# Attention outputs turned by VectorE in 32 by 32 blocks instead of by TensorE

**Profile.** How to read it: one execution, slowest core, us unless ns; L and a number is a source line. 1 busy time by engine, 2 the same in 40 slices (tenths; PEclk the granted TensorE clock), 3 DMA queues, 4 the chain that set the end, 5 groups by cost and what they waited for, 6 DMA issues and landing times.

```text
span 1147.9 us, 38350 instructions
## 1 busy us (share of the span) xinstructions
PE 1085.5 (95%) x16320; PEld 586.5 (51%) x16320; DVE 836.5 (73%) x2250; ACT 766.0 (67%) x1583; POOL 193.6 (17%) x351
## 2 busy tenths in 40 slices
PE   6588999999999999999989989999999999999978
PEld 5343555554555454544555645574555554454445
DVE  3789877978779898872667777798877988887020
ACT  5356775578764778777774577547876477877941
POOL 4342211112010112100241051111211001110020
PEclk9799999999999999999999999999999999999999
DMA  9600040104000004000122204000400000000000
GB/s 273 96 4 2 22 51 2 40 3 71 2 3 11 31 3 67 6 2 3 40 43 30 90 10 63 3 21 3 65 8 3 11 13 3 2 3 2 3 20 19
DMA packets 32379, 32.79 MB, mean 29 GB/s; under 512 B 4560, under 2 KB 31440, under 8 KB 32208
## 3 DMA queue, kind: packets, MB, share of 16 engines
q1 hardware_dynamic: 31664, 29.81, 13.4%
q10 hardware_dynamic: 544, 0.53, 0.1%
HBM read 10.10 MB, written 4.19 MB: 12 GB/s over the span
## 4 chain that ended last, share of the span: by engine, by line
PE 78%; ACT 11%; DVE 3%; issue 2%; POOL 1%; POOLq 0%; DVEq 0%; ACTq 0%
PE psum L1085 46%; PE psum L1124 19%; ACT probs L902 7%; PE psum L1091 4%; PE psum L1092 3%; PE psum L1093 3%; ACT xn L910 1%; DVE row_max L970 1%; PE psum L1191 1%; ACT hT L939 1%; PE psum L1173 1%; ACT h_part L942 1%; ACT o_sb L917 1%; DVE scratch L975 1%; PE psum L1195 1%
## 5 line engine op out<-in xcount | busy, mean ns | idle before, releaser
L902 ACT ACTIVATE probs<-psum 128x512 f32<-128x512 f32 (+3 forms) x1280 | 597.9, 540 | 258.2 <-PE psum L1085 254.7
L970 DVE TENSOR_REDUCE row_max<-psum 128x1 f32<-128x512 f32 x768 | 500.2, 684 | 71.7 <-PE psum L1085 68.7
L1085 PE MATMUL psum<-k_stack,q_stack 96*32 96x512 bf16 (+3 forms) x5120 | 403.5, 351 | 6.1 <-DVE rest L1048 2.1
L1085 PE MATMUL psum<-q_stack,k_stack 98*32 98x512 bf16 (+3 forms) x5120 | 390.6, 349 | 10.5 <-issue 5.5
L1124 PE MATMUL psum<-probs,values 128*32 128x512 f32 (+3 forms) x2560 | 295.8, 532 | 13.8 <-POOL probs L872 6.0
L975 DVE CUSTOM_DVE_ANT_0 scratch<-psum,causal 128x128 bf16<-128x128 f32 (+3 forms) x512 | 241.8, 483 | 63.0 <-issue 48.4
L1085 PEld LDWEIGHTS psum<-k_stack,q_stack 96*32 96x32 bf16 x5120 | 146.9, 96 | 191.2 <-issue 54.9
L872 POOL TENSOR_SCALAR_AFFINE_SELECT probs<-probs 128x256 f32<-128x256 f32 x256 | 103.3, 408 | 761.5 <-ACT probs L902 759.6
L1085 PEld LDWEIGHTS psum<-q_stack,k_stack 98*32 98x32 bf16 x5120 | 147.4, 96 | 161.1 <-issue 36.8
L1085 PE MATMUL psum<-wdown_g,relu 128*32 128x256 f32 x2048 | 131.8, 379 | 0.0
L1124 PEld LDWEIGHTS psum<-probs,values 128*32 128x32 f32 x2560 | 77.6, 110 | 65.4 <-ACT o_sb L917 13.5
(11 more groups left out here) (88 smaller groups left out, 596.8 us busy)
## 6 DMA issues: line engine op xcount, KB each, us to landing
q_stack<-part SPq DMA_DIRECT2D x96, 128.0 KB, 4.7
xs<-x SPq DMA_DIRECT2D x8, 512.0 KB, 3.8
out<-xs SPq DMA_DIRECT2D x16, 256.0 KB, 2.1
k_stack<-part SPq DMA_DIRECT2D x48, 64.0 KB, 3.3
wdown_g<-w_down SPq DMA_DIRECT2D x2, 1024.0 KB, 9.9
relu<-w_mod SPq DMA_DIRECT2D x1, 1024.0 KB, 7.8
probs<-w_up SPq DMA_DIRECT2D x1, 1024.0 KB, 10.4
relu<-w_mod ACTq DMA_DIRECT2D x1, 512.0 KB, 5.6
```

The source lines that it names most:

```text
L902: nc.scalar.activation(probs[:, u % PROBS, h, first:], psum[:, bank_of[step], first:], ACT.Exp, scale=SCALE).then_inc(s_exp, 1)
L970: nc.vector.tensor_reduce(to, psum[:, bank, :], AX_X, ALU.max).then_inc(s_max_free, 1)
L1085: last = nc.tensor.matmul(to[slices(t, VW)], w[:, slices(t, VW)], moving, start=start, stop=stop, skip_group_check=True)
```

**Old kernel.**

- median of 3 runs: 1150.5 us (1148.92 to 1150.96)
- profiled execution: 1149.57 us, span 1147.9 us
- TensorE busy: 1085.5 us (95%), 16320 matmuls
- VectorE busy: 836.5 us (73%)
- ScalarE busy: 766.0 us (67%)
- chain that ended last: TensorE 78%, ScalarE 11%, VectorE 3%

**Task.**

```python
h = _layernorm(x) * (1 + ca) + sa
q = (h @ wq.T).reshape(b, s, NKV, GS, HD)      # NKV = 4 groups of GS = 4 heads, HD = 16
k = (h @ wk.T).reshape(b, s, NKV, HD); v = (h @ wv.T).reshape(b, s, NKV, HD)
att = jnp.where(causal, -jnp.inf, jnp.einsum('bsgmd,btgd->bgmst', q, k) / HD ** 0.5)
ctx = jnp.einsum('bgmst,btgd->bsgmd', jax.nn.softmax(att), v).reshape(b, s, DIM)
x = x + ga * (ctx @ wo.T)
h = _layernorm(x) * (1 + cb) + sb
x = x + gb * (relu(h @ W1 + b1) @ W2 + b2)
```

**Modification.** VectorE's transposition turns each 32 by 32 block of a tile by itself. The four heads' outputs lie in four strips of 32 rows, so VectorE turns the PSUM bank in blocks into `o_tok`, takes the reciprocals of the sums, scales into `ctx_tok`, and after every second round turns the block tile back into `ctxT`. The `oT` and `ctxT` fills, ScalarE's two copies and their semaphores are gone. The rows of `wo` are put into the matching order on the host. The first value product of the next round waits for the first of the VectorE instructions instead of for ScalarE's copy. In the host-side model the last value product of a round no longer waits for the `oT` of the round before. Ten pieces of the MLP's second product, not eight, are kept for the end of the kernel.

```diff
+KEPT = 10
         if kind == "values":
-            if j == tiles_of(c) - 1 and (c, g) != (0, 0):
-                when.append(self.get("oT", GROUPS * c + g - 1))
...
+        elif kind == "turn":
+            _, c, g = step
+            self.done[("o", GROUPS * c + g)] = self.on_dve(CHUNK, ready)
+            self.on_dve(CHUNK // 2, self.dve + DVE_LATENCY)
+            if g % DH:
+                self.done[("ctxT", c, g // DH)] = self.on_dve(CHUNK, self.dve + DVE_LATENCY)
...
-            pieces += [("fill", "oT", pc, pg, 0)]
+            pieces += [("turn", pc, pg)]
...
-                pieces += fill("ctxT", before, DH) + fill("wo", before, CT // 2)
+                pieces += fill("wo", before, CT // 2)
...
-                pieces += fill("down", before, CT // 2)[:2 * MT if c < last else MT]
+                pieces += fill("down", before, CT // 2)[:2 * MT if c < last else 2 * MT - KEPT]
...
-    kept = fill("down", last - 1, CT // 2)[MT:]
-    steps = [("fill", "oT", *rounds[-1], 0)] + kept[:2] + fill("ctxT", last, DH) + kept[2:3] + fill("wo", last, CT // 2)
-    steps += stats("ln2", last) + stats("xn2", last) + kept[3:] + fill("hT", last, DH)
+    kept = fill("down", last - 1, CT // 2)[-KEPT:]
+    steps = [("turn", *rounds[-1])] + kept[:KEPT // 2] + fill("wo", last, CT // 2)
+    steps += stats("ln2", last) + stats("xn2", last) + kept[KEPT // 2:] + fill("hT", last, DH)
...
         # ScalarE
-                elif round_ends(step):
-                    act.wait_ge(s_pv, rounds.at(step))
-                    nc.scalar.activation(o_sb[:], psum[:, OUT_BANK, :], ACT.Copy).then_inc(s_o, 1)
-                elif what == "ctxT":
-                    nc.scalar.activation(ctxT[:, n, :], src, ACT.Copy).then_inc(done, 1)
...
         # VectorE
+                elif kind == "turn":
+                    _, c, g = step
+                    wait_past(dve, s_turn, turn_at(c, g, 0))
+                    dve.wait_ge(s_pv, GROUPS * c + g + 1)
+                    nc.vector.transpose(o_tok[:].rearrange("p b v -> p (b v)"), psum[:, OUT_BANK, :]).then_inc(s_turn, 1)
+                    dve.wait_ge(s_turn, turn_at(c, g, 1))
+                    nc.vector.reciprocal(inv_sum[:], o_tok[:, :, HD]).then_inc(s_turn, 1)
+                    dve.wait_ge(s_turn, turn_at(c, g, 2))
+                    nc.vector.tensor_tensor(ctx_tok[:, :, g % DH, :], o_tok[:, :, 0:HD],
+                                            inv_sum[:].unsqueeze(2).to_broadcast([P, CHUNK // VW, HD]),
+                                            ALU.mult).then_inc(s_turn, 1)
+                    if g % DH:
+                        if c:
+                            wait_filled(dve, fill_end("wo", c - 1, CT // 2 - 1))
+                        dve.wait_ge(s_turn, turn_at(c, g, 3))
+                        nc.vector.transpose(ctxT[:, g // DH, :],
+                                            ctx_tok[:].rearrange("p b s d -> p (b s d)")).then_inc(s_turn, 1)
-                elif what == "oT":
-                    o = shape_oT(bank)
-                    nc.vector.reciprocal(inv_sum[:], o[:, :, :, HD]).then_inc(s_inv, 1)
-                    nc.vector.tensor_tensor(ctx_tok[:, :, n, :].rearrange("p i (m d) -> p i m d", m=GH), ...)
...
         # TensorE, first value product of a round
-                            pe.wait_ge(s_o, GROUPS * c + g)
+                            pe.wait_ge(s_turn, turn_at(*before_round(c, g), 1))
...
         # TensorE
-                elif what == "oT":
-                    pe.wait_ge(s_o, GROUPS * c + n + 1)
-                    for i in range(CT):
-                        last = nc.tensor.transpose(to[:, slices(i)], o_sb[:, slices(i)], ident[:])
-                elif what == "ctxT":
-                    wait_drained(pe, "oT", c, GROUPS - 1)
-                    for i in range(CT):
-                        last = nc.tensor.transpose(to[:, slices(i)], ctx_tok[:, i]...[:, slices(n)], ident[:])
                 elif what == "wo":
-                            wait_drained(pe, "ctxT", c, k)
+                            pe.wait_ge(s_turn, turn_at(c, DH * k + 1, 4))
...
+    w_o = np.asarray(L0_attn_wo).T.reshape(DH, DH, GH, HD, D).transpose(0, 2, 1, 3, 4).reshape(D, D)
```

More of the change, by code:

```diff
@@ L189, in ready @@
             return max(self.get("neg"), self.frees[-RING], min(self.free.values()))
+        if kind == "turn":
+            return self.get("summed", GROUPS * step[1] + step[2])
         if kind == "ln2":
@@ L208, in ready @@
             when.append(self.get("vT", c))
-        elif what == "oT":
-            when.append(self.get("o", GROUPS * c + n))
-        elif what == "ctxT":
-            when.append(self.get("oT", GROUPS * c + GROUPS - 1))
         elif what == "wo":
@@ L268, in take @@
             if j == tiles_of(c) - 1:
-                self.done[("o", GROUPS * c + g)] = self.on_act(CHUNK, done)
+                self.done[("summed", GROUPS * c + g)] = done
         elif kind == "max":
@@ L322, in take @@
                 bank = self.done[("v", c)] = self.on_dve(CHUNK // 2, done)
-            elif what == "oT":
-                bank = self.done[("oT", GROUPS * c + n)] = self.on_dve(300, self.on_dve(110, done))
-            elif what in ("ctxT", "up"):
-                bank = self.done[("ctxT" if what == "ctxT" else "relu", c, n)] = self.on_act(1.1 * CHUNK, done)
+            elif what == "up":
+                bank = self.done[("relu", c, n)] = self.on_act(1.1 * CHUNK, done)
             elif what in ("wo", "down"):
@@ L548, in adaln_block @@
     vTs = tally(lambda s: ends(s) and s[1] == "kv")
-    oTs = tally(lambda s: ends(s) and s[1] == "oT")
+    turned = Tally(plan, lambda s: 3 + s[2] % DH if s[0] == "turn" else 0)
     biases = tally(lambda s: last_tile(s, "xn2"))
@@ L609, in adaln_block @@
         probs = sb("probs", [P, PROBS, GH, CHUNK])
-        o_sb = sb("o_sb", [P, CHUNK])
-        inv_sum = sb("inv_sum", [P, CT, GH])
-        ctx_tok = sb("ctx_tok", [P, CT, GROUPS, GH * HD])
+        inv_sum = sb("inv_sum", [P, CHUNK // VW])
+        o_tok = sb("o_tok", [P, CHUNK // VW, VW])
+        ctx_tok = sb("ctx_tok", [P, CHUNK // VW, DH, HD])
         ctxT = sb("ctxT", [P, DH, CHUNK])
@@ L643, in adaln_block @@
         s_pv = sem("values_done")
-        s_o = sem("o_copied")
         s_const = sem("constants_ready")
@@ L670, in adaln_block @@
         s_apart = sem("waits_standing_alone")
-        s_inv = sem("inv_sum_ready")
+        s_turn = sem("outputs_turned")
         def unit_columns(c, j):
@@ L686, in fill_end, with before_round, turn_at @@
             return ("fill", what, c, n, PIECES.get(what, 1) - 1)
-        def shape_oT(bank):
-            return psum[:, bank, :].rearrange("p (i m v) -> p i m v", i=CT, m=GH)
+        def before_round(c, g):
+            return (c, g - 1) if g else (c - 1, GROUPS - 1)
+        def turn_at(c, g, plus):
+            return turned.at(("turn", c, g), plus - 3 - g % DH)
         def wait_past(eng, semaphore, value):
@@ L948, in _ @@
                     split_high(step, DH)
-                elif what == "ctxT":
-                    wait_filled(act, step)
-                    nc.scalar.activation(ctxT[:, n, :], src, ACT.Copy).then_inc(done, 1)
                 elif what == "gate":
@@ L1054, in _ @@
                                           .rearrange("p (t g d) -> p t g d", t=CT, g=GROUPS)).then_inc(done, 1)
-                elif what == "oT":
-                    o = shape_oT(bank)
-                    wait_filled(dve, step)
-                    nc.vector.reciprocal(inv_sum[:], o[:, :, :, HD]).then_inc(s_inv, 1)
[L1059 to L1063, removed]
                 elif what in ("xT", "hT"):
@@ L1187, in _ @@
                                       ident[0:GROUPS * HD, 0:GROUPS * HD])
-                elif what == "oT":
-                    pe.wait_ge(s_o, GROUPS * c + n + 1)
-                    for i in range(CT):
-                        last = nc.tensor.transpose(to[:, slices(i)], o_sb[:, slices(i)], ident[:])
-                elif what == "ctxT":
-                    wait_drained(pe, "oT", c, GROUPS - 1)
-                    for i in range(CT):
-                        last = nc.tensor.transpose(to[:, slices(i)], ctx_tok[:, i].rearrange("p g d -> p (g d)")[:, slices(n)],
-                                      ident[:])
                 elif what == "wo":
@@ L1238 @@
     w_kv = np.concatenate([np.asarray(L0_attn_wv), by_channel(np.asarray(L0_attn_wk), GROUPS)], 0).T
+    w_o = np.asarray(L0_attn_wo).T.reshape(DH, DH, GH, HD, D).transpose(0, 2, 1, 3, 4).reshape(D, D)
     arrays = {
-        "x": np.asarray(L0_attn_x), "w_q": w_q, "w_kv": w_kv, "w_o": np.asarray(L0_attn_wo).T,
+        "x": np.asarray(L0_attn_x), "w_q": w_q, "w_kv": w_kv, "w_o": w_o,
         "w_up": np.asarray(L0_ffn_W1), "b_up": np.asarray(L0_ffn_b1).reshape(MT, P).T,
```

**Effect.** Run time went up by 0.57%.

The changed kernel takes 1156.1 us (median of 9 runs) against 1150.0 us: 1.0057 times the time before, interval 1.0039 to 1.0075. It is slower by 0.6%, where a gain of 24 us was forecast.

The account below looks back on a forecast made before the run. The prediction took TensorE, busy for 95% of the span, to bound the kernel where the change acts. Its terms, 28 + 3 - 7 = 24 us gained, gave 1126 us, range 1114 to 1141.

Parts of the forecast that it names:

- took back 7 us for it: First value products after a round's end: waiting behind maxima in VectorE's queue for the output bank, about 7 us lost.
- 28 us of TensorE's work go, nearly all on the path: TensorE: 32 groups of output transpositions (20.2 us) and eight of context transpositions (8.2 us) removed, nearly all on the path.
- 3 us from changes of form: TensorE: a few changes between full and narrow products go too, perhaps 3 us, estimated from 0.14 us issue gaps.
- VectorE's transpositions cost 33 us of busy time and stay under TensorE: VectorE: 48 added transpositions of 128x512 at 0.69 us, 33 us; 90 or 91% busy between 900 and 1000 us.
- The forecast's own counter-case: Value products await two maxima, or transpositions take twice the pass: 37 us lost against 28, near 1160 us; slower 0.06.

**Why the prediction was wrong.**

The forecast was 1126 us, and the kernel took 1156.1. In the sequence of runs at the end of this part, about 25 of these 30 us are TensorE's saving, which was put at 28 + 3 us and was worth 5.5; VectorE's transpositions, put at nothing, cost 6.5; the late release of the output bank cost 10.5 and not 7; and the new order gave back 5.4.

**The main cause of the loss: the output bank is given back by VectorE's queue instead of by ScalarE.** With ScalarE's copy alone put back, VectorE turning the copy and everything planned anew, the kernel took 1145.6 us: 10.6 us less than the changed kernel and 4.4 less than before. In the fixed order of before the same exchange, with VectorE's turn at another place of the list, was worth 50 us (1200.8 against 1151.0). And the kernel before, with its copy moved to the later place and planned anew around it, took 1208.5 us, more than the late release was expected to cost. So the direction is shown three times, and the size hangs on the order. The traces show the delay: the release began 0.5 us behind a round's last value product before and 3.6 us after. The forecast saw that VectorE's queue would decide when the bank comes free, but took back 7 us for it, as a direct wait of the first value products. Such waits were only 5.9 us in the changed kernel, because the planner puts the value products off; in the fixed order, where it can't, they were 39.1.

Where the cost comes out instead is seen in the fixed order: 35.3 us more idle time of TensorE and 22.5 us more clock loss (the share of the clock that was not granted, times the span). Between the two planned kernels it is not. The bank's waits fell by 4.7 us and those for xn, the normalised input, by 2.6 (9.6 to 7.0), but other waits rose by as much; of the 9.1 us by which the span is shorter with the copy back, 3.6 are clock loss and 6.0 busy time of TensorE. Which change of the order brings those 6.0 is not shown.

**"28 us of TensorE's work go, nearly all on the path": mis-sized, and the path was not TensorE's alone.** A run kept the order and the early release of before, with VectorE's transpositions cut to 32 columns, so that most outputs were not turned. It has 192 fewer matmuls than before, 14 us more busy time on VectorE and 0.9 us of memsets at the start, and took 1144.5 us, 5.5 less than before. Busy time less clock loss fell by 23.4 us in it (19.6 in the changed kernel), but idle time grew by 12.1 and clock loss by 4.5. There, matmul against matmul from 120 to 1060 us, the 26 groups of output transpositions and six groups of context transpositions that went were worth 5.9 us, where the 0.63 and 1.02 us that a group takes in the chain of before make 22.5. In quiet stretches a group was worth about 0.4 us; in others the next wait grew: over the span, narrow products waited 8.3 us for exponentials instead of 2.4, and 3.4 instead of 2.1 for a part that VectorE subtracts. In that order the removal was worth a fifth of the forecast's 28 us.

**"3 us from changes of form": not separable.** It is inside the 19.6 to 23.4 us, and of the 0.14 us gaps that it was worked out from, the chain of before shows one in front of a group of output transpositions (at 930.18 us).

**"VectorE's transpositions cost 33 us of busy time and stay under TensorE": the size was right, the cost was not nothing.** They took 34.0 us, and between 900 and 1000 us, where the forecast looked, VectorE was busy for 91%, as it said. Cut to 32 columns, they gave back 6.5 us with the early release, and 6.0 us in the changed kernel, where the cut shortens the release as well. What the forecast did not look at is the first chunk: between 80 and 120 us VectorE was busy for 37.1 of 40 us before, more than TensorE with 34.9. The changed kernel ends this chunk 7.5 us later than before and takes 1.0 us less for all that follows. With the copy put back it ended 5.3 us later, in the changed kernel with short transpositions 3.9; what makes up the rest there is not shown.

**The clock was not in the sum.** It took 13.9 us more in the changed kernel, behind stalls of 0.3 to 2.4 us, alone or several close together. The nine runs of the changed kernel lean the same way: the fastest took 1153.1 us at a mean clock of 0.979, the slowest 1162.6 us at 0.968. That the missing full-width transpositions were to blame is refuted as a general cause: the kernel with the late copy kept them all and had 0.962, and the run with the order and release of before lacked them and had 0.988 in two of five executions, as before. "TensorE: Matmul & The Clock Gate" of the Trainium skill, under "Terms", puts the penalty of throttled time at the share of the clock that is missing; the changed kernel's trace agrees, with products of one form at 0.43 us behind its last stall and 0.23 us later, and the clock loss is formed that way.

The sum that the runs support, from before at 1150.0 us: TensorE's transpositions removed at fixed order, with ScalarE's copy and short VectorE transpositions, -5.5 (1144.5); VectorE's transpositions at full length, +6.5 (1151.0); planning anew, with ten pieces of the MLP's second product kept for the end instead of eight, -5.4 (1145.6); release by VectorE and planning for it, +10.5 (1156.1). Each of these times has an interval of about 2 us to either side. The steps were measured in this sequence; in another one the sizes differ, as the 50 us in the fixed order show. The forecast's own counter-case, 1160 us because first value products wait out two queued maxima in front of the turn, named nearly the right time and the right queue, but by luck: it set 37 us of direct waits against 28 us saved, where 5.9 us of such waits and 5.5 us of saving were measured.

What stays open: how much of the 12 us of idle time in the run with the short transpositions an order planned for it would remove. That wasn't tried.

**What to carry to other kernels.**

Let the engine that gets to it soonest give a PSUM bank back, even if that costs an instruction: ScalarE's 0.62 us copy looked like waste, and with it the next round's products started 2.2 us behind the last ones instead of 5.2. Before pricing work taken off the busiest engine, look at what it would wait for next, and at each stage by itself; TensorE at 95% busy, with waits of a few microseconds, didn't mean that 28 us less work made 28 us less time. And where stalls are followed by slices at half clock, count them about twice: here 12.2 us more idle time came with 13.9 us more clock loss.

**What the runs showed of the hardware.**

A VectorE product with both inputs in SBUF can be held up by GpSimd. After, the product with the reciprocals reads `o_tok` and `inv_sum`, both in SBUF; its median is 425 ns, and two of 32 took over 2 us. From the timeline of the kernel after:

```profile
140.23 2.38 POOL L840 TENSOR_TENSOR xs<-xs,bdown_g 128x1024 f32<-128x1024 f32 x1 [2.19 <-ACT xn L914]
...
140.48 2.42 DVE L1019 TENSOR_TENSOR ctx_tok<-o_tok,inv_sum 128x256 f32<-128x256 f32 x1
```

It ended 0.3 us behind GpSimd's addition, and so did the other one, at 985 us. Where VectorE began first, by 0.02 us at 272.85 us, its product took the usual 425 ns, and GpSimd's addition 2.65 us instead of 2.37. Before, the same product read one input from PSUM, and its mean was 424 ns. "SBUF — State Buffer" of the Trainium skill, under "Who interferes with whom", says that a VectorE instruction with two SBUF inputs contends with a GpSimd instruction that reads SBUF; the trace agrees, and the 3.8 us that the group gained (13.6 to 17.4) are mostly these two.

VectorE's transposition of 128x512 float32, in blocks of 32 by 32, took 706 ns from PSUM in the changed kernel (median of 32) and 704 ns from ScalarE's copy in SBUF (mean of 32); for 128x32 it took 204 ns from SBUF.
